# Attention over 16 images: the two statistics products ahead of a step's keys, and the normalisation dispersed among GpSimd's other work

**Profile.** The page is one execution under the profiler, slowest core; times in us unless marked ns, Lnnn a source line. Parts: engine busy times, 40 slices in busy tenths (PEclk is TensorE's granted clock), DMA queues, the critical chain, the costliest instruction groups (busy, mean ns, idle before and its releaser), DMA issues.

```text
span 3080.6 us, 40479 instructions
## 1 busy us (share of the span) xinstructions
PE 2930.0 (95%) x12864; PEld 2383.6 (77%) x12864; DVE 2016.1 (65%) x2581; ACT 1483.8 (48%) x2126; POOL 1946.0 (63%) x1130
## 2 busy tenths in 40 slices
PE   6999999999999999999999999999999999999996
PEld 4778787787877878778787887878778788787885
DVE  6766766667566675766757567576665756767562
ACT  4454544535455453544535445454454544545352
POOL 3675766747567575765757657475675766757564
PEclk9999999999999999999999999999999999999998
DMA  7878879787796877878778787887878779687775
GB/s 251 260 210 257 256 220 280 227 249 241 219 300 205 268 231 218 282 225 269 235 229 267 219 283 215 251 251 243 271 222 250 249 217 300 213 268 231 225 234 169
DMA packets 265782, 747.99 MB, mean 243 GB/s; under 512 B 18720, under 2 KB 18720, under 8 KB 257312
## 3 DMA queue, kind: packets, MB, share of 16 engines
q1 hardware_dynamic: 130320, 477.16, 53.9%
q10 hardware_dynamic: 135312, 268.46, 25.4%
HBM read 437.27 MB, written 308.28 MB: 242 GB/s over the span
## 4 chain that ended last, share of the span: by engine, by line
PE 67%; POOL 11%; DMA 9%; issue 6%; DVE 3%; ACT 3%; ACTq 1%; DVEq 0%; POOLq 0%; SPq 0%
PE ring L775 31%; PE attended L775 19%; PE bank L775 16%; DMA turned<-squares_dram 9%; POOL turned L399 7%; POOL x_in L388 2%; POOL probs L393 2%; DVE neg_max L617 1%; PE ring L816 1%; DVE v_lo L640 1%; ACT turned_hi L484 1%; ACT o_hi L499 1%; ACT probs L478 1%; ACTq L492 1%; ACT q_hi L471 0%
## 5 line engine op out<-in xcount | busy, mean ns | idle before, releaser
L399 POOL TENSOR_TENSOR turned<-turned,turned_hi 128x1024 fp32r<-128x1024 f32 x512 | 1245.2, 2462 | 97.7 <-ACT turned_hi L484 96.9
L393 POOL TENSOR_SCALAR probs<-probs,row_scale 128x1024 f32<-128x1024 f32 x512 | 575.9, 1126 | 989.8 <-DVE row_scale L621 988.3
L478 ACT ACTIVATE probs<-bank,neg_max 128x1024 f32<-128x1024 f32 x512 | 572.1, 1117 | 1051.5 <-DVE neg_max L617 1050.3
L775 PE MATMUL ring<-y_hi,w_now 128*128 128x512 f32 x3072 | 971.3, 390 | 9.7 <-DVE y_lo L612 8.0
L617 DVE TENSOR_REDUCE neg_max<-bank 128x1 f32<-128x1024 f32 x512 | 610.8, 1216 | 248.2 <-PE bank L775 234.4
L775 PEld LDWEIGHTS ring<-y_hi,w_now 128*128 128x128 f32 x3072 | 577.9, 188 | 132.8 <-issue 9.1
L484 ACT ACTIVATE turned_hi<-turned 128x1024 fp32r<-128x1024 f32 x512 | 513.5, 1052 | 221.1 <-DMA turned<-squares_dram 220.4
L625 DVE STREAM_TRANSPOSE blocks<-probs 128x1024 f32<-128x1024 f32 x512 | 602.2, 1219 | 10.2 <-DVE rows L651 7.2
L775 PE MATMUL ring<-y_lo,w_now 128*128 128x512 f32 x1536 | 598.7, 390 | 0.0
L775 PE MATMUL attended<-turned_hi,v_hi 128*128 128x512 f32 x1024 | 420.8, 411 | 83.9 <-POOL turned L399 73.7
L775 PE MATMUL bank<-k_hi,q_hi 128*128 128x512 f32 x1024 | 410.8, 401 | 21.4 <-ACT probs L478 8.6
(11 more groups left out here) (57 smaller groups left out, 2745.9 us busy)
## 6 DMA issues: line engine op xcount, KB each, us to landing
squares_dram<-blocks SPq DMA_DIRECT2D x512, 512.0 KB, 6.6
turned<-squares_dram ACTq DMA_DIRECT2D x256, 1024.0 KB, 10.6
w_now<-w_split_dram SPq DMA_DIRECT2D x62, 1536.0 KB, 8.5
x_in<-x_dram SPq DMA_DIRECT2D x64, 512.0 KB, 7.5
rows<-x_dram SPq DMA_DIRECT2D x128, 256.0 KB, 5.9
out_dram<-rows SPq DMA_DIRECT2D x128, 256.0 KB, 7.8
w_split_dram<-w_now SPq DMA_DIRECT2D x2, 1536.0 KB, 7.0
blocks<-w_qkv_dram SPq DMA_DIRECT2D x2, 768.0 KB, 9.0
```

The costliest lines, as they stand in the source:

```text
L393: pool.tensor_scalar(probs[:, t, :], probs[:, t, :], row_scale[:, t:t + 1], 1.0, ALU.mult, ALU.mult).then_inc(probs_ready, 1)
L399: pool.tensor_tensor(turned[:, :, pair, :], turned[:, :, pair, :].bitcast(F32), turned_hi[:, :, pair, :].bitcast(F32), ALU.subtract).then_ ...
L478: act.activation(probs[:, t, :], scores_of(t), ACT.Exp, bias=neg_max[:, t:t + 1], accum_out=row_sum[:, t:t + 1]).then_inc(exp_ready, 1)
L775: done = nc.tensor.matmul(psum, left, right, start=(m == 0), stop=(m == final))
```

**Starting point.**

- time, median of 3 runs (range): 3077.68 us (3076.01 to 3078.19)
- profiled execution: own time, span: 3082.64 us, 3080.6 us
- TensorE (PE) matmul busy: 2930.0 us, 95% of the span
- VectorE (DVE) busy: 2016.1 us, 65%
- GpSimd (POOL) busy: 1946.0 us, 63%
- ScalarE (ACT) busy: 1483.8 us, 48%
- mean granted TensorE clock: 0.981
- chain that ended last, share of the span: PE 67%, POOL 11%, DMA 9%, issue 6%, DVE 3%, ACT 3%

**Task.**

```python
def _attention_block(x, gn_weight, gn_bias, qkv_w, qkv_b, out_w, out_b):   # x: 16 x 512 x 32 x 32, f32
    mean = jnp.mean(x, axis=(1, 2, 3), keepdims=True)
    var = jnp.var(x, axis=(1, 2, 3), keepdims=True)
    y = (x - mean) / jnp.sqrt(var + EPS)
    y = y * gn_weight[None, :, None, None] + gn_bias[None, :, None, None]
    y = y.reshape(b, c, s).transpose(0, 2, 1)               # s = 1024
    q, k, v = jnp.split(y @ qkv_w.T + qkv_b, 3, axis=-1)    # 4 heads of 128
    attn = softmax(einsum('bhqd,bhkd->bhqk', q, k) * scale)
    o = einsum('bhqk,bhkd->bhqd', attn, v)
    return x + (o @ out_w.T + out_b)                        # back in x's layout
```

**Patch.** In step 3 (of every batch but the last) TensorE makes the mean product before the last two score tiles and the variance product right after them, ahead of the keys; before, the mean stood between the scores and the keys, and the variance behind the queries. VectorE's two small finishes move along. GpSimd's `gains` and `normalise(0)` go between the low parts of step 3; in step 4 `normalise(2)` and `normalise(3)` go between the scalings instead of between the low parts.

```diff
@@ segment
-    before = [("mean", 0, 0)] if s == 3 and not last else []
-    after = [("variance", 0, 0)] if s == 3 and not last else []
-    return turned + before + keys + after + ([("project", 0, m) for m in range(CC)] if s == 7 else [])
+    before = [("mean", 0, 0), ("variance", 0, 0)] if s == 3 and not last else []
+    return turned + before + keys + ([("project", 0, m) for m in range(CC)] if s == 7 else [])
@@ GpSimd, batch
                     if scored:
-                        for t in range(TILES):
-                            scale(ahead, t)
+                        scale(ahead, 0)
+                        scale(ahead, 1)
+                    if s == 4 and not last:
+                        normalise(2)
+                        normalise(3)
+                    if scored:
+                        scale(ahead, 2)
+                        scale(ahead, 3)
                     if attends:
                         low_part(here, 0)
                         low_part(here, 1)
-                    if s == 4 and not last:
-                        normalise(2)
-                        normalise(3)
+                    if s == 3 and not last:
+                        gains(b + 1)
+                        normalise(0)
                     if attends:
                         low_part(here, 2)
                         low_part(here, 3)
                     if s == 3 and not last:
-                        gains(b + 1)
-                        normalise(0)
                         normalise(1)
@@ VectorE, batch
                         inverse(ahead, 1)
+                    if results and results[0][0] == "mean":
+                        finish_next()
                     o_part(b, s - 1)
@@
                         inverse(ahead, 3)
-                    if results and results[0][0] == "mean":
+                    if results and results[0][0] == "variance":
                         finish_next()
@@ TensorE, batch
                     attend_pairs(s - 1, 2)
-                    while results and results[0][0] == "tv":
+                    while results and results[0][0] in ("tv", "mean"):
                         fill(results.pop(0))
```

**Estimate beforehand.** TensorE was taken to bound the kernel, losing one wait per batch in step 4; saving likeliest 2.5 us (0.8 to 3.5) times 15 is 38 us, giving 3040 us, range 3008 to 3072.

**Effect.** Change in run time: +0.31%.

| | before | after |
|---|---|---|
| time, median of 5 runs (range) | 3077.68 us (3075.7 to 3080.79) | 3088.10 us (3079.73 to 3092.99) |
| ratio to before, 95% interval | | 1.0031 [1.0018, 1.0045] |
| profiled execution: own time, span | 3082.64 us, 3080.6 us | 3079.73 us, 3077.8 us |
| PE, DVE, POOL, ACT busy | 2930.0, 2016.1, 1946.0, 1483.8 us | 2925.8, 2024.3, 1902.4, 1479.9 us |
| mean granted clock, profiled execution | 0.981 | 0.983 |

The kernel became 0.3% slower. The profiled execution is the quickest of the five after the change and has the highest clock of them, so its trace shows where the waits went, but not the whole loss: the other four took 3082.2 us at a clock of 0.981, 3088.1 at 0.979, and 3093.0 twice at 0.978. The profiled execution of before, 3082.64 us, lies above the range of its five runs, so the two traces by themselves would say that the kernel became faster.

The account below looks back on a forecast made before the run.

Parts of the forecast that it names:

- Step 4: Where TensorE waits for GpSimd's low parts; next scores were to begin 3.2 us earlier per batch, with 2.5 us likeliest saved.
- Step 3: The variance product no longer waits 1.1 us for the keys' bank; counted as nothing, since the next scores wait for q_lo.
- the sum: Saving per batch: between 0.8 us and 3.5 us, likeliest 2.5, times 15 is 38 us, giving 3040 us.
- The low parts: In step 4, with two normalisations moved into GpSimd's idle 3.66 us, TensorE's wait falls from about 4.9 to under 1 us.
- the wait left behind VectorE's maximum: In step 4, next scores need the maximum behind y_lo, estimated at 1505.5, and its exponential; about 2.6 us of wait left.
- the clock behind that wait: In step 4, the remaining wait of about 2.6 us may still lower TensorE's clock, then 0.55 for about 6 us.
- a clock that still falls: The low end of the saving: 0.8 us per batch if TensorE's clock still falls.
- The strongest way to the other side: Waits behind y_lo and for q_lo in step 3 both lower the clock; 1 us net lost per batch, 3092 us; slower 0.10.
- The price of 2.4 us: Estimated cost of TensorE's lower clock, near 1.2 GHz, behind each such wait in step 4 or step 3.

**Why the prediction was wrong.**

**The outcome.** The change was forecast to take the kernel from 3077.68 to 3040 us, and it took 3088.10, a ratio of 1.0031 [1.0018, 1.0045]. Two things make this up. Step 4 gained almost nothing: 0.23 us per batch in the profiled executions, where 2.5 had been forecast. Step 3, which the sum had at nothing, lost: the main cause of the 0.3% is a lower clock of TensorE behind a wait that the early products made longer.

**The low parts: right.** The prediction said that moving GpSimd's two normalisations into its idle time would bring TensorE's wait for the low parts in step 4 from 4.9 us per batch to under 1 us. After the change no such wait is left in step 4. The 4.9 us were too many: they were 73.7 us shared out over 15 batches, but 7.0 us of that is one wait in the last batch, which carries no statistics, and 61.4 us, 4.1 per batch, lie in step 4.

**The step that failed: the wait left behind VectorE's maximum, and the clock behind that wait.** TensorE's next scores need VectorE's maximum, which stands behind four y_lo (low parts of the next batch's input), and ScalarE's exponential. The prediction saw this and let the y_lo end a little earlier, at 1505.5 instead of 1506.1 us, an estimate that no row carried, so that the next scores would begin 3.2 us earlier with a wait of 2.6 us. Measured, the four y_lo went from 8.40 to 8.85 us, the maximum began 5.0 us after the last matmul of its scores instead of 4.5, and the wait in front of the next scores is 4.13 us. So TensorE waits as long in step 4 as it did, 4.1 us per batch before and after. The next scores do begin earlier, by 1.83 us in the mean of 15 batches, but mostly because the matmuls at the lower clock now stand behind them: the way from there to step 6 became 1.60 us longer, and 0.23 us is left (45.84 to 45.61 from step 4 to 6). The sum had 0.8 us per batch for a clock that still falls and took 2.5 as likeliest; the clock fell behind this wait in all 15 batches.

**Why y_lo became no faster.** A y_lo and a GpSimd instruction exclude each other: a y_lo takes 1.27 us alone, and 3.13 and 3.41 us beside low parts. Before the change the y_lo met two normalisations and one low part and took 1.94, 1.28, 2.06 and 3.13 us; after it two of them meet a low part each, which holds them up for longer (2.42 us alone against 1.2). Less GpSimd work in their way did not make them faster. The Trainium skill's page "SBUF — State Buffer", section "Who interferes with whom", says that a VectorE instruction with two SBUF inputs contends with a GpSimd instruction that reads SBUF, and that the ports they share are an exclusive lock; the single durations here agree. No run took this contention away, so its share of the wait is read from the single durations alone.

**That VectorE's queue holds the next scores was tried from both sides.** With step 4's normalisations moved and nothing else, the kernel took 3080.16 us, a ratio of 1.0008 [0.9994, 1.0021], with 71.1 us of waits for the exponential in place of those for the low parts. With the changed kernel's two maxima put ahead of two of the y_lo, and nothing else, it took 3030.38 us, 0.9839 [0.9821, 0.9856]: the wait fell from 4.1 to 1.7 us, no lower clock followed it any more, and step 4 to 6 fell to 42.06 us, 3.55 us per batch under the changed kernel.

**Step 3: the wait only moves, as predicted, but into one piece.** In step 3 TensorE waited 1.1 us before the variance product, and then again before the next scores, which need q_lo, the low part of the queries. The prediction took the first wait as nothing saved, because the next scores stand behind q_lo. That was right in waits: in step 3 the trace of before has 15.7 us for the variance product and 5.3 for q_lo, and after it has 24.7 us for q_lo. But before, 1.05 and 0.72 us lay apart with 12 matmuls between them, and now it is about 1.7 us at a stretch, up to 2.5. Behind some of these waits the granted clock is 0.50: 8 matmuls in 3.2 us instead of 14.

**This made the kernel slower, not only no faster.** The two early products alone, with GpSimd as before, took 3086.06 us, 1.0028 [1.0016, 1.0041], at a median clock of 0.978 against 0.982. With four unread matmuls per batch put into the wait of the changed kernel, the time is 3077.99 us, 0.9997 [0.9987, 1.0006], and the clock 0.984, although the scores still start only when q_lo is there. In the changed kernel's own trace, the 12 batches without the lower clock behind this wait take 41.97 us from step 2 to 4, against 42.04 before the change, and the 3 batches with it 43.95. So the main cause of the 0.3% is the lower clock behind the longer wait for q_lo, and not the wait itself. What stays unseen is a trace of one of the longer executions after the change: the profiled one, 3079.73 us, has 3 such batches of 15; that the others have more is inferred from their mean clock.

**The strongest way to the other side** was named as just this, lower clock behind both waits, with 3092 us; it was given one chance in ten. It was too low a chance because the wait of about 2 us was set down as harmless in the sum, though none of its rows showed what follows a wait of that length. The price of 2.4 us for each such wait was on the high side: 8 matmuls 0.43 us apart instead of 0.23 are 1.6 us.

**What to carry to other kernels.**

Before counting an engine's wait as saved, look for the next thing that the same instruction stream waits for, and ask whether it gets earlier at all; here one queue (y_lo, maximum, exponential) held TensorE for 4.1 us per batch, as long as the wait that was removed, and changing that queue's order as well made the kernel 1.6% faster than before the change. Durations of VectorE and GpSimd instructions that overlap are best read one by one, since an instruction that meets a longer partner waits longer, even when the total work falls. Two short waits of TensorE are not the same as one of their sum: before the change, waits of 1.05 and 0.72 us with work between them were followed by the lower clock in none of 15 batches, and the single wait that replaced them, up to 2.5 us long, in 3 of 15.

**What was not expected of the hardware.**

A wait of 2.27 us was followed by TensorE's clock at 0.50 for 3.2 us, and one of 2.48 us in the same execution was not. The five executions after the change took 3079.73 to 3092.99 us, longer as their mean clock was lower, from 0.983 to 0.978. The kernel before scatters in the same way, over 25 executions from 3067.85 us at 0.986 to 3087.72 us at 0.979, so the scatter itself is not the change's doing. The Trainium skill's page "TensorE: Matmul & The Clock Gate", section "What's actually happening", says that the activity monitor's window runs free of the kernel; that waits of one length fare differently agrees with it, though no run here shows the monitor itself.

Products of no use paid for themselves: sixty matmuls of 512 columns in the waits took the ratio to before from 1.0031 to 0.9997.
